# Norm chain on 8 partitions, norms copied by GpSimd, and all noise made on GpSimd, in a graph layer on one core

## The diff under test

GpSimd copies affine to norms. The last add of a first batch to share goes from GpSimd to VectorE, and all eight noises are made on GpSimd, after share is finished; before, VectorE made three. The squares are summed by TensorE into 8 partitions x 128 columns, the root and one Newton step run there, and TensorE spreads the result over the partitions. The features are left in PSUM, ScalarE rounds them into feats_hi, and total, feats and feats_lo are made by halves. Three blocks of the product of the high parts are opened early instead of four.

```diff
 # GpSimd
+            pool.memset(chunk_cols[:], 0.0).then_inc(consts_zero, 1)
+            pool.memset(chunk_cols[:].rearrange("p s m -> p (s m)")[:, 0:S * S:S + 1], 1.0).then_inc(chunks_ready, 1)
+            pool.tensor_copy(chunk_rows[0:S], ident[0:S, 0:S].unsqueeze(2).to_broadcast([S, S, P])).then_inc(chunks_ready, 1)
...
+            def note(g, parity):
+                pool.wait_ge(affine_ready, g + 1)
+                pool.tensor_copy(norms[:, ds(g, 1)], affine[:, parity:parity + 1]).then_inc(norms_ready, 1)
...
                     normalise(j, k)
+                    note(j * RING + k, k % 2)
                     sum_first(j, k)
...
-            sum_first(STEPS - 1, RING - 2)
-            for c in NOISE_POOL:
-                make_noise(pool, c, noise_pool)
+            pool.wait_ge(share_summed, B // G + 1)
+            for c in range(S):
+                make_noise(c)
...
-            pool.wait_ge(noise_dve, 1)
+            pool.wait_ge(noise_ready, 2)
             low_h(0, 0)
             low_h(1, 1)
 # ScalarE
-            act.wait_ge(total_ready, 1)
-            for half in (slice(0, H), slice(H, N)):
+            for n, half in enumerate(HALVES):
+                act.wait_ge(total_ready, n + 1)
                 act.activation(avg_sq[:, half], total[:, half], ACT.Square,
                                scale=1.0 / (B * H_SCALE)).then_inc(avg_sq_ready, 1)
-            act.activation(avg[:], total[:], ACT.Copy, scale=1.0 / (B * H_SCALE)).then_inc(avg_ready, 1)
-            act.wait_ge(col_v_ready, 1)
-            act.activation(col_sqrt[:], col_v[:], ACT.Sqrt).then_inc(col_sqrt_ready, 1)
+            act.wait_ge(norm_sq_ready, 1)
+            act.activation(norm[0:S], ps[0:S, NORMS, P:2 * P], ACT.Sqrt).then_inc(norm_ready, 1)
+            act.wait_ge(guess_ready, 1)
+            act.activation(guess_sq[0:S], guess[0:S], ACT.Square).then_inc(guess_sq_ready, 1)
+            for n, half in enumerate(HALVES):
+                act.wait_ge(feats_ready, n + 1)
+                act.copy(feats_hi[:, half], ps[:, FEATS, half]).then_inc(feats_hi_ready, 1)
 # VectorE
-                    if q == G - 1 and not first:
-                        note(g - 1, (k - 1) % 2)
...
             invert(B // G - 1)
-            note(B // G - 1, 1)
+            dve.wait_ge(h1_ready, B - 2 * G + 1)
+            dve.wait_ge(share_summed, B // G - 2)
+            dve.tensor_tensor(share[:], share[:], x1[:, RING - 2, 0], ALU.add).then_inc(share_summed, 1)
+            dve.wait_ge(affine_ready, B // G)
...
-            dve.tensor_tensor(total[:], ps[:, SUM], share[:], ALU.add).then_inc(total_ready, 1)
-            make_noise(dve, 1, noise_dve)
-            make_noise(dve, 3, noise_dve)
...
+            for half in HALVES:
+                dve.tensor_tensor(total[:, half], ps[:, SUM, half], share[:, half], ALU.add).then_inc(total_ready, 1)
+            dve.wait_ge(norm_summed, 1)
+            dve.tensor_scalar(ps[0:S, NORMS, P:2 * P], ps[0:S, NORMS, 0:P], NORM_MIN ** 2, None,
+                              ALU.max).then_inc(norm_sq_ready, 1)
+            dve.wait_ge(norm_ready, 1)
+            dve.reciprocal(guess[0:S], norm[0:S]).then_inc(guess_ready, 1)
+            dve.wait_ge(guess_sq_ready, 1)
+            dve.scalar_tensor_tensor(out=ps[0:S, NORMS, 2 * P:3 * P], in0=guess_sq[0:S], scalar=-0.5,
+                                     in1=ps[0:S, NORMS, P:2 * P], op0=ALU.mult, op1=ALU.mult).then_inc(excess_ready, 1)
+            dve.wait_ge(excess_ready, 1)
+            dve.scalar_tensor_tensor(out=inv_rows[0:S], in0=ps[0:S, NORMS, 2 * P:3 * P], scalar=1.5,
+                                     in1=guess[0:S], op0=ALU.add, op1=ALU.mult).then_inc(inv_norm_ready, 1)
+            for n, half in enumerate(HALVES):
+                dve.wait_ge(row_done, n + 1)
+                dve.scalar_tensor_tensor(out=ps[:, FEATS, half], in0=total[:, half], scalar=1.0 / (B * H_SCALE),
+                                         in1=ps[:, ROWS, half], op0=ALU.mult, op1=ALU.mult).then_inc(feats_ready, 1)
+            for n, half in enumerate(HALVES):
+                dve.wait_ge(feats_hi_ready, n + 1)
+                dve.tensor_tensor(feats_lo[:, half], ps[:, FEATS, half], feats_hi[:, half].bitcast(F32),
+                                  ALU.subtract).then_inc(feats_lo_ready, 1)
 # TensorE
-                mm = pe.matmul(ps[:, COLS, s:s + 1], avg_sq[:, s * P:s * P + P], ones[:, 0:1], start=True, stop=True)
+                mm = pe.matmul(ps[0:S, NORMS, 0:P], chunk_cols[:, s], avg_sq[:, s * P:s * P + P],
+                               start=(s == 0), stop=(s == S - 1))
...
+            pe.wait_ge(inv_norm_ready, 1)
+            for s in range(S):
+                mm = pe.matmul(ps[:, ROWS, s * P:s * P + P], chunk_rows[0:S, s], inv_rows[0:S], start=True, stop=True)
...
-            for s in range(4):
+            for n, half in enumerate(HALVES):
+                pe.wait_ge(feats_hi_ready, n + 1)
+                for s in range(FEATS):
+                    similar(s, feats_hi, feats_hi, opens=True, halves=(half,))
+            pe.wait_ge(feats_lo_ready, 2)
```

More of the change, by code:

```diff
@@ L100, in gnn_program @@
         ones = keep("ones", [P, P])
+        chunk_cols = keep("chunk_cols", [P, S, S])
         w_in = keep("w_in", [P, P])
@@ L168, in gnn_program @@
         zeros = place(q + 8 * ROW, "zeros", [P, H], F32)
-        avg = place(q + 8 * ROW, "avg", [P, N], F32)
-        avg_sq = place(q + 9 * ROW, "avg_sq", [P, N], F32)
-        feats = place(q + 10 * ROW, "feats", [P, N], F32)
+        avg_sq = place(q + 8 * ROW, "avg_sq", [P, N], F32)
         feats_hi = place(q + 9 * ROW, "feats_hi", [P, N], F32R)
-        feats_lo = place(q + 11 * ROW, "feats_lo", [P, N], F32R)
-        wide = [place(q + row * ROW, f"wide{row}", [P, S, P], F32) for row in (11, 14)]
+        chunk_rows = place(q + 10 * ROW, "chunk_rows", [P, S, P], F32)
+        norm, guess, guess_sq, inv_rows = (place(q + 11 * ROW + k * 4 * P, n, [P, P], F32) for k, n in
+                                           enumerate(("norm", "guess", "guess_sq", "inv_rows")))
+        feats_lo = place(q + 13 * ROW, "feats_lo", [P, N], F32R)
+        wide = place(q + 14 * ROW, "wide", [P, S, P], F32)
         nmask = place(q + 8 * ROW, "nmask", [P, S, N], BF16)
@@ L183, in gnn_program @@
         ps = ctx.enter_context(nc.psum_tensor("ps", [P, 4, N], F32))
-        SUM, COLS, ROWS, Y = 0, 1, 2, 3
+        SUM, NORMS, ROWS, FEATS, Y = 0, 1, 2, 3, 3
         HALVES = (slice(0, H), slice(H, N))
@@ L200, in gnn_program @@
         consts_zero = sem("consts_zero")
+        chunks_ready = sem("chunks_ready")
         params_in = sem("params_in")
@@ L209, in gnn_program @@
         pairs_in = [sem(f"pairs_in{c}") for c in range(S)]
-        noise_pool = sem("noise_pool")
-        noise_dve = sem("noise_dve")
+        noise_ready = sem("noise_ready")
         halves_ready = sem("halves_ready")
@@ L225, in gnn_program @@
         total_ready = sem("total_ready")
-        avg_ready = sem("avg_ready")
         avg_sq_ready = sem("avg_sq_ready")
-        sumsq_done = sem("sumsq_done")
         col_v_ready = sem("col_v_ready")
@@ L235, in gnn_program @@
         feats_ready = sem("feats_ready")
+        feats_lo_ready = sem("feats_lo_ready")
+        norm_summed = sem("norm_summed")
+        norm_sq_ready = sem("norm_sq_ready")
+        norm_ready = sem("norm_ready")
+        guess_ready = sem("guess_ready")
+        guess_sq_ready = sem("guess_sq_ready")
+        excess_ready = sem("excess_ready")
+        inv_norm_ready = sem("inv_norm_ready")
         sim_done = sem("sim_done")
@@ L284, in gumbel_of @@
                 "p (n k) -> p n k", k=2)
[L287 to L293, removed]
         SUMS_DONE = {T1: 1, T3: 2, T2: 3, T4: 4}
@@ L385, in _ @@
             pool.memset(share[:], 0.0).then_inc(share_zero, 1)
+            pool.memset(chunk_cols[:], 0.0).then_inc(consts_zero, 1)
             pool.wait_ge(consts_ready, 10)
+            pool.wait_ge(consts_zero, 2)
+            pool.memset(chunk_cols[:].rearrange("p s m -> p (s m)")[:, 0:S * S:S + 1], 1.0).then_inc(chunks_ready, 1)
+            pool.tensor_copy(chunk_rows[0:S], ident[0:S, 0:S].unsqueeze(2).to_broadcast([S, S, P])).then_inc(chunks_ready, 1)
             pool.wait_ge(share_zero, 1)
@@ L421, in _, with make_noise @@
                 normalise(STEPS - 1, k)
+                note((STEPS - 1) * RING + k, k % 2)
                 if k < RING - 2:
                     sum_first(STEPS - 1, k)
-            sum_first(STEPS - 1, RING - 2)
-            for c in NOISE_POOL:
-                make_noise(pool, c, noise_pool)
+            def make_noise(c):
+                pool.wait_ge(pairs_in[c], 16)
+                pool.tensor_tensor(noise[:, c], gumbel_of(c)[:, :, 1], gumbel_of(c)[:, :, 0],
+                                   ALU.subtract).then_inc(noise_ready, 1)
+            pool.wait_ge(share_summed, B // G + 1)
+            for c in range(S):
+                make_noise(c)
```

(93 more changed lines are left out.)

## The program it belongs to

```python
h  = relu(layernorm(x))                    # over the 1024 nodes
x_avg  = mean of h over the batches        # 1024 nodes x 128 features
x_norm = x_avg / max(norm(x_avg), 1e-12)
sim = (x_norm @ x_norm.T + 1) * 0.5
adj = (sim + gumbel[:, 0] > 1 - sim + gumbel[:, 1])
adj_sym = clip(adj + adj.T, 0, 1)
nmask   = clip(adj_sym + eye, 0, 1)
common  = nmask @ nmask.T
struct  = where(adj_sym * (common > 1) > 0, common / common.max() * common, 0)
W  = adj * struct
Wn = dinv[:, None] * W * dinv[None, :]     # dinv = column sums of W to the power -0.5
out = x + (Wn applied to h @ weight) + bias
```

## Where the time went without the edit

| | |
|---|---|
| median of 3 runs | 889.57 us (889.12 to 892.22) |
| the profiled execution: time, span | 890.62 us, 888.4 us |
| TensorE matmul | busy 820.2 us, 92% |
| VectorE | busy 732.7 us, 82% |
| ScalarE | busy 445.4 us, 50% |
| GpSimd | busy 245.5 us, 28% |
| 11 to 24 us: DMA | 391 GB/s |
| 37 to 50 us: VectorE, DMA | busy 13.00 of 13.00 us, 338 GB/s |
| 122 to 130 us: GpSimd, granted clock of TensorE | busy 7.95 of 8.00 us, 0.67 |
| 130 to 140 us: granted clock of TensorE | 0.50 |

### One profiled run, no edit

The page is one execution under the profiler, slowest core; times in us unless marked ns, Lnnn a source line. Parts: engine busy times, 40 slices in busy tenths (PEclk is TensorE's granted clock), DMA queues, the critical chain, the costliest instruction groups (busy, mean ns, idle before and its releaser), DMA issues.

```text
span 888.4 us, 14093 instructions
## 1 busy us (share of the span) xinstructions
PE 820.2 (92%) x4722; PEld 422.5 (48%) x4722; DVE 732.7 (82%) x1018; ACT 445.4 (50%) x583; POOL 245.5 (28%) x229
## 2 busy tenths in 40 slices
PE   2988858894999999999999999999999999999997
PEld 0333336442555555555555555554555554555553
DVE  5999987697887888888888888888778887888885
ACT  2777732696455444444445455445454544444450
POOL 2656572001122322222222222322223222222220
PEclk9999986997999999999999999999999999999999
DMA  9799990000122332222222223322233222222212
GB/s 360 281 318 341 367 368 0 1 1 1 47 97 105 112 116 96 97 95 96 95 95 97 96 96 118 117 97 97 95 117 115 101 95 97 95 96 95 95 48 95
DMA packets 28778, 109.99 MB, mean 124 GB/s; under 512 B 2865, under 2 KB 2993, under 8 KB 27697
## 3 DMA queue, kind: packets, MB, share of 16 engines
q1 hardware_dynamic: 28720, 109.13, 34.0%
HBM read 75.56 MB, written 33.55 MB: 123 GB/s over the span
## 4 chain that ended last, share of the span: by engine, by line
PE 77%; DVE 13%; issue 5%; ACT 3%; DMA 1%; POOL 0%; SPq 0%; DVEq 0%; ACTq 0%
PE ps L1071 64%; DVE halves L672 4%; PE ps L1052 3%; PE ps L1054 3%; PE ps L1053 3%; DVE halves L668 2%; DVE norms L660 2%; PE ps L994 1%; ACT edges_t L559 1%; DMA bias_sb<-in_L_gnn_bias_dram 1%; PE ps L986 1%; ACT weights L547 1%; DVE share L698 1%; PE ps L1021 1%; DVE mean_var L674 1%
## 5 line engine op out<-in xcount | busy, mean ns | idle before, releaser
L1071 PE MATMUL ps<-right,left 128*128 128x512 f16 x2688 | 593.0, 380 | 15.0 <-ACT left L514 10.8
L1071 PEld LDWEIGHTS ps<-right,left 128*128 128x128 f16 x2688 | 260.0, 98 | 320.7 <-issue 18.2
L432 POOL TENSOR_TENSOR h_lo<-h,h_hi 128x1024 f16<-128x1024 f32 x64 | 170.3, 2660 | 493.7 <-ACT h_hi L500 487.0
L514 ACT CAST left<-z 128x512 f16<-128x512 f32 x224 | 129.8, 616 | 195.7 <-DVE z L826 109.4
L839 DVE TENSOR_TENSOR left<-z,left 128x512 f16<-128x512 f32 x224 | 148.0, 683 | 22.9 <-ACT left L514 22.9
L864 DVE SCALAR_TENSOR_TENSOR result<-result,bias_sb,x 128x1024 f32<-128x1024 f32 (+1 forms) x65 | 138.0, 2124 | 0.1
L496 ACT ACTIVATE h<-x,norms 128x1024 f32<-128x1024 f32 x64 | 79.3, 1239 | 93.8 <-POOL h_lo L432 93.8
L953 PE MATMUL ps<-x,ident 128*128 128x512 f32 x188 | 86.2, 610 | 24.2 <-ACT x L460 24.2
L1052 PE MATMUL ps<-w_hi,h_hi 128*128 128x128 f16 x512 | 89.1, 219 | 0.1
L1053 PE MATMUL ps<-w_lo,h_hi 128*128 128x128 f16 x512 | 89.0, 219 | 0.0
L1054 PE MATMUL ps<-w_hi,h_lo 128*128 128x128 f16 x512 | 89.0, 219 | 0.0
(11 more groups left out here) (121 smaller groups left out, 592.7 us busy)
## 6 DMA issues: line engine op xcount, KB each, us to landing
x<-in_x_dram SPq DMA_DIRECT2D x32, 1024.0 KB, 7.3
x<-in_x_dram SPq DMA_DIRECT2D x64, 512.0 KB, 4.0
out_dram<-result SPq DMA_DIRECT2D x63, 512.0 KB, 2.9
x<-in_L_gnn_gumbel_dram SPq DMA_DIRECT2D x6, 1024.0 KB, 8.3
pairs<-in_L_gnn_gumbel_dram SPq DMA_DIRECT2D x2, 1024.0 KB, 7.9
out_dram<-result SPq DMA_DIRECT2D x2, 256.0 KB, 2.3
w_in<-in_adj_dram SPq DMA_DIRECT2D x1, 64.0 KB, 6.6
bias_sb<-in_L_gnn_bias_dram SPq DMA_DIRECT2D x1, 0.5 KB, 6.6
```

What stands on the lines that cost most here:

```text
L432: pool.tensor_tensor(h_lo[:, parity], h[:], h_hi[:, parity], ALU.subtract).then_inc(h_lo_ready, 1)
L514: act.copy(left[:, parity, k, 0], z[:, of]).then_inc(left_hi_ready, 1)
L1071: mm = pe.matmul(bank(BANK[k]), left[:, parity, k, left_part, i * P:i * P + P], right[:, right_half, i, RIGHT[k]], start=(k in OPENS and n ...
```

## On the chip

New time over old: 0.9766, so faster.

| | before | after |
|---|---|---|
| median | 889.97 us (4 runs) | 869.58 us (868.96 to 869.68, 4 runs) |
| ratio, 95% interval | | 0.9766 (0.9751 to 0.9781) |
| the profiled execution: time, span | 890.62 us, 888.4 us | 868.96 us, 867.2 us |
| reciprocal of the last group of statistics | 113.94 us | 103.53 us |
| start of total | 128.23 us | 111.28 us |

The kernel became 20.4 us faster. Read down the table, the lead grows by 10.4 us in the loop of statistics, 6.5 us at its end, 4.0 us in the norm chain and 1.2 us in the products and comparisons: 22.2 us at the last comparison. From the first store of the output to the last it takes 644.3 us before and 645.2 us after, so 0.9 us of the lead is lost again.

The account below looks back on a forecast made before the run. The prediction took VectorE to bound the statistics loop at 6.48 us a group, then a ring of 5.8 to 6.0 us. Gains of 7 + 6.6 + 3 = 16.6 us gave 873 us, range 866 to 882.

Parts of the forecast that it names:

- the loop of statistics: Stretch of fourteen groups, each 6.48 us and bound by VectorE; forecast to gain 0.5 us a group, 7 us in all.
- the norm chain: From the start of total to the last products, 16.6 us; forecast at about 13.5 us, so 3 us off.
- the copy of norms: VectorE copy in each group, 1.41 us, ending with GpSimd's add to share; without it about 5.1 us of VectorE work left.
- the ring: GpSimd's add, square root, reciprocal, Newton steps and first normalisation in each group; estimated at 5.8 to 6.0 us.
- the fear that the loads might hold it: Loads must run at about 360 GB/s; they or the ring may keep the loop at its present pace, leaving 880 us.
- The end of the statistics: From last affine constants to total; with GpSimd idle VectorE takes about 5 us, TensorE's sum decides: 6.6 us off.
- The add moved to VectorE: At the end of the statistics, it may delay the last Newton steps by 1.1 us, under cover of TensorE's sum.
- The forecast way to a slower end: GpSimd's late noises hold up low parts of h, then ScalarE's copies of transposed edges: some 895 us; slower given 0.03.

## Looking back

### Why the prediction was right

Forecast were 873 us and a range of 866 to 882; 869.6 us came out. The direction and the three places of the gain were right; two terms were too small, one was missing, and one was taken as independent that isn't.

- **Main cause: the copy of norms no longer waits on VectorE.** It brought about half of the 20.4 us. The prediction read the 1.41 us of an 8-column copy as a wait for GpSimd's add to share, during which it started and with which it ended, and forecast 7 us of gain in the loop of statistics from it. The reading holds: with only this copy put back on VectorE the kernel took 880.2 us, 10.6 more; with the copy on VectorE as a reduce, at the same place, it took 869.7 us, none more, since that form ended after 0.10 us in the midst of the add. The Trainium skill (SBUF — State Buffer, Who interferes with whom) says that VectorE and GpSimd share a port pair as an exclusive lock, that tensor_scalar and copies may need it, and that tensor_reduce on this chip never does; by the 1.40 and 0.10 us the traces agree.
- **The size of that term was off.** The prediction held that the loop would then be bound by a ring (GpSimd's add, the square root, the reciprocal, the Newton steps and the first normalisation, each of which needs the one before) of 5.8 to 6.0 us, so that fourteen groups would gain 0.5 us each. The ring came out at 5.72 us, so each group gained 0.76 us, and the loop 10.4 us (the last reciprocal moved from 113.94 to 103.53 us). The mechanism was right: with GpSimd's add cut to half its columns the group fell on to 5.23 us, at 400 GB/s, so the ring held the loop, and the fear that the loads might hold it did not come true.
- **The end of the statistics: 6.6 us forecast, 6.5 measured.** The two affine operations and two additions that waited behind GpSimd took 10.5 us together and take 4.1 us; what decides now is TensorE's sum over the batches, which ends at 111.19 us. With the noises started early again, all else as changed, the kernel took 875.1 us, 5.5 more: total started 3.9 us later, and the rest came from TensorE, which ran the sums of squares in 3.59 us and not 1.92 after the longer pause. The add moved to VectorE did stretch GpSimd's first Newton step, from 0.20 to 1.11 us, and TensorE's sum covered it, as forecast: VectorE still waited 1.23 us for that sum.
- **The norm chain: 3 us forecast, 4.0 measured, and 1.2 us more in the products, which the sum left out.** The reasons that the prediction gave (halves, fewer columns, features in PSUM) are not all of the 4.0 us. The change has two parts, the statistics (GpSimd's copy of norms, the add moved to VectorE, the noises after share) and the norm chain. With the new chain beside the old statistics, where TensorE still ran the squares at half clock, the way from the start of total to the first product with a low part shortened from 16.6 to 14.3 us, 2.3 us. In the changed kernel TensorE's pause ahead of the squares was 1.6 us and not 8.6, and the squares ran in 1.92 us and not 3.58, 1.7 us that the prediction didn't name. So it is in part luck that 3 came near 4.0. The products ran at a granted clock of 0.98 and not 0.84, nearer to its upper level of 2.4 GHz; they did so (0.99) also with the old chain and the new statistics, and not (0.89) with the new chain and the old statistics.
- **Treating this term as one of its own was a mistake.** The new chain with the old statistics took 889.07 us, nothing less than before. The new statistics with the old chain took 877.8 us, 11.5 less than before. Both together gave 20.4, so almost 9 us belong to the pair. Most of that is the old chain beside GpSimd's noises, which now start late: three of its operations on 8 columns took 1.82 us each and not 0.17, and its copy to 1024 columns 2.35 and not 0.70, 6.6 us together. The new chain keeps these steps in PSUM and on ScalarE, and doesn't wait. Another 1.5 us are the squares: with both parts together they ran at full clock (1.92 us), and in 3.44 us at a granted clock of 0.55 with the old chain, after a pause of 2.05 us. The prediction did name the features in PSUM as out of GpSimd's way, but not that the old chain would have suffered.
- **The forecast way to a slower end did not come.** Late noises were to hold up ScalarE's copies of the transposed edges. The noises took 1.89 us each, where 2.1 to 2.6 were expected, and ended at 124.98 us, ahead of the first comparison at 125.24 us, and ScalarE had ended its last work on h at 129.54 us, 6.3 us before the first copy at 135.80 us.
- **Left open:** the second stage, untouched by the change, took 645.2 us from first store to last and not 644.3. The other kernels lay between 644.4 and 645.5 us. The lowest two of all had the old norm chain (644.3 and 644.4 us), but by one trace of each kernel no cause is shown. This also leaves open why the new chain alone, 1.7 us ahead at the last comparison, gained nothing in the median: its second stage took 645.5 us.

### What to carry to other kernels

A tiny instruction that takes over a microsecond may be waiting inside its own span: look for what ends when it ends, and consider another form of the same operation before moving it. When work is moved to a shared resource or to a later time, price what then runs beside it: here two changes were worth 11.5 and 0 us alone and 20 us together. When one engine is relieved, follow the ring that takes over to its length before multiplying by the number of turns.

### What the runs showed of the hardware

- VectorE operations of 8 float32 columns waited out whole GpSimd instructions: a tensor_scalar (1.40 us beside the add; 1.82 us beside a noise) and a tensor_tensor with two inputs in SBUF (1.82 us). A reduce (0.10 us), a reciprocal (0.20 us) and the statistics instructions (0.64 to 0.68 us) did not. The tensor_scalar took 0.11 us where GpSimd had no long instruction open. Behind GpSimd's row of noises each of three such operations in turn waited about one noise: it got in after each, and not after all. (GpSimd's noises took 1.90 us each.)
- It works the other way round as well: GpSimd's first Newton step, 4 columns, took 1.11 us instead of 0.20 beside a VectorE addition of 1.22 us, and ended with it.
- A VectorE reciprocal of 8 x 128 took 0.94 us and of 128 x 8 0.20 us, while other operations on 8 x 128 took 0.28 to 0.29 us against 0.17 us. A chain put on few partitions and many columns pays for this one step.
- TensorE's squares ran in 1.9 us after pauses of 1.6 us, and in 3.6 us after pauses of 5.2 and 8.1 us. In the old form (one moving column, 128x128 weights) they took 3.4 us after a pause of 2.05 us, at a granted clock of 0.55.
